# A relational graph network: fixed places of a quad's tiles in PSUM, counts beside the sums, means ahead of the weights, 448 nodes at a time

### What does this kernel compute?

```python
def _rgcn_layer(x, src, dst, edge_type, w_rel, root, bias):
    N = x.shape[0]
    seg = dst * NUM_REL + edge_type
    xs = x[src]
    sums = jax.ops.segment_sum(xs, seg, num_segments=N * NUM_REL)
    cnt = jax.ops.segment_sum(jnp.ones(seg.shape, x.dtype), seg, num_segments=N * NUM_REL)
    mean = (sums / jnp.maximum(cnt, 1.0)[:, None]).reshape(N, NUM_REL, -1)
    return jnp.einsum('nrd,rdo->no', mean, w_rel) + x @ root + bias

edge_type = jnp.argmax(msg[:, 16:-16], axis=1)        # msg: 200000 x 42
h = jax.nn.relu(_rgcn_layer(x, src, dst, edge_type, w_rel1, root1, b1))
out = _layernorm(x + _rgcn_layer(h, src, dst, edge_type, w_rel2, root2, b2))
```

### Which lines change?

Each tile of a quad gets a fixed place (start and width) in the window of its PSUM bank, so that no offset is read at run time; the window is 39 nodes, and planes of relations lie one after the other. The counts are an eleventh plane of the same bank and of the ring. The node step is a half lap of 448 nodes (7 octs of tiles) instead of a block of 128. The counts of a half are broadcast over the partitions by products with a selecting matrix, VectorE takes the reciprocal and multiplies the sums by it, and only then do the weights multiply the means: the ten relations and the root accumulate in one PSUM bank, with channels on the partitions. The result is turned back for the store. Edge types are turned through DRAM, and hidden rows and counts of layer 1 are kept in DRAM for layer 2. The diff, cut to its core:

```diff
-PER = 7
-TWIN = 14
-QWIN = 51
-RN = PER * P
+LAPS = 14
+HALVES = 2 * LAPS
+OCTS = 7
+HN = 448
+RN = 2 * HN
+START = (0, 5, 12, 19)
+WIDE = (13, 16, 18, 20)
+WN = 20
+TCOL = R * WN
+QWIN = START[3] + WIDE[3]
 # GpSimd
-            g_.memset(zero_b[:], 0.0).then_inc(consts_done, 1)
-            g_.memset(hit_typ[:], 0.0).then_inc(consts_done, 1)
...
+            for o in range(OCTS):
                 for j in range(GT):
                     gather(0, o, j, idx_t[:, o * GT + j:o * GT + j + 1])
+                if o == 0:
+                    g_.memset(eps[:], EPS).then_inc(consts_done, 1)
+                    g_.affine_select(out=sel[:], in_=sel[:], compare_op=ALU.not_equal, fill=1.0, base=0,
+                                     pattern=[[-1, R], [0, P]], channel_multiplier=1).then_inc(consts_done, 1)
+                    g_.memset(hit_typ[:], 0.0).then_inc(consts_done, 1)
+                    g_.memset(zero_b[:], 0.0).then_inc(consts_done, 1)
...
+                        pool.wait_ge(rows_saved, 16 * HALVES)
+                            pool.wait_ge(agg_ready[o], before)
+                            for j in range(GT - SHORT if is_(b, HALVES - 1) and o == OCTS - 1 else GT):
+                                gather(l, o, j, idx_s[:, par, o * GT + j:o * GT + j + 1])
 # TensorE
+                def aggregate(l, b, par, o, h):
+                    bank = ps_agg[(par + o) % 2][:, h, :]
+                    used = (R + 1 - l) * QWIN
+                    t_.matmul(bank[:, 0:used], lhsT=zero_b[:, 0:P], rhs=zero_b[:, 0:used], start=True, stop=False)
+                    sums = bank[:, 0:R * QWIN].rearrange("p (r n) -> p r n", n=QWIN)
+                    for j in range(4):
+                        jj = 4 * h + j
+                        lo, w = START[j], WIDE[j]
+                        ins = t_.matmul(sums[:, :, lo:lo + w], lhsT=rows[:, o, jj, :],
+                                        rhs=S[:, (par + o) % 2, jj, :].rearrange("p (r n) -> p r n", n=WN)[:, :, 0:w],
+                                        start=False, stop=(j == 3 and l == 1))
+                        if l == 0:
+                            t = o * GT + jj
+                            ins = t_.matmul(bank[:, R * QWIN + lo:R * QWIN + lo + w],
+                                            lhsT=hit_typ[:, par, t * R:t * R + P], rhs=hit[:, par, t, 0:w],
+                                            start=False, stop=(j == 3))
+                def spread(l, b, k, made, counts):
...
+                    else:
+                        pe.wait_ge(scaled[k - 1], made)
+                    for c in range(2):
+                        ins = t_.matmul(ps_bc[:, c, 0:n], lhsT=sel[:, 2 * k + c, :], rhs=cnt_b[:, 0:n],
+                                        start=True, stop=True)
+                    ins.then_inc(bc_ready[k], 1)
+                def transform(l, b, what, before, made, counts):
...
+                            ins = t_.matmul(ps_out[:, 0:n], lhsT=wall[l][:, r, :], rhs=mean[:, r, 0:n], start=False,
+                                            stop=(r == R - 1))
+                PIECES = {(1, 1): (0,), (2, 0): (1,), (2, 1): (2,), (3, 0): (3,), (3, 1): (4,)}
+                TYPES = {(3, 1): (-1, 0, 1), (4, 0): (2, 3), (4, 1): (4, 5), (5, 0): (6, 7), (5, 1): (8, 9)}
...
+                    for k in range(5):
+                        spread(l, b, k, n, HALVES * 16)
+                        transform(l, b, (-1, 0, 1)[:1] if k == 0 else (2 * k - 2, 2 * k - 1), HALVES - 1, n, HALVES * 16)
+                    transform(l, b, (8, 9), None, n, None)
+                    turn_back(b, n)
 # VectorE
+                def divide(l, b, par, k, before, made):
+                    n = nodes_of(b)
+                    two = ps_bc[:, :, 0:n]
+                    dve.wait_ge(bc_ready[k], made)
+                    v_.reciprocal(two, two).then_inc(rc_done[k], 1)
+                    dve.wait_ge(rc_done[k], made)
...
+                    v_.tensor_tensor(mean[:, 2 * k:2 * k + 2, 0:n], two, ring[:, 2 * k:2 * k + 2, par * HN:par * HN + n],
+                                     ALU.mult).then_inc(scaled[k], 1)
-                    v_.tensor_reduce(out=z_s[:, :], in_=prod[:, lo:hi, :].rearrange("p r o -> p o r"), op=ALU.add,
-                                     axis=AX.X).then_inc(red_done, 1)
 # ScalarE
+                    a_.activation(outT[:, 0:n], ps_out[:, 0:n], (ACT.Relu, ACT.Identity)[l], bias=bias[l][:, 0:1]
+                                  ).then_inc(outT_taken, 1)
-                            ins = a_.activation(prod[:, 2 + r, :], ps_y[q][:, c * C:(c + 1) * C], ACT.Copy,
-                                                scale=rc_s[:, r:r + 1])
```

More of the change, by code:

```diff
@@ L1092 @@
 NATF = (CHUNKS - 1) * P
[L1093 to L1096, removed]
+START = (0, 5, 12, 19)
[3 more added lines that the diff above has]
+QWIN = START[3] + WIDE[3]
+USED = (R + 1) * QWIN
+RING = RN + QWIN
+HE = HT * P
+NH = HN // 4
+ENDN = N - (HALVES - 1) * HN
+ENDE = E - (HALVES - 1) * HE
+ENDP = ENDE // HT
+ENDJ = ENDE - ENDP * HT
+SHORT = TPAD - TILES
+REALQ = -(-TILES // 4)
+assert 0 < ENDN <= HN and ENDN % 4 == 0 and TPAD >= TILES and SHORT < GT
 PE_ = mybir.EngineType.PE
@@ L1142, in gnn_kernel @@
         typ_taken = sem("typ_taken")
[L1144 to L1152, removed]
+        comb_saved = sem("comb_saved")
+        comb_in = sem("comb_in")
+        idx_a = sem("idx_a")
@@ new lines, in gnn_kernel @@
+        cnt_saved = sem("cnt_saved")
+        cnt_in = sem("cnt_in")
+        bc_ready = [sem(f"bc_ready{k}") for k in range(5)]
+        rc_done = [sem(f"rc_done{k}") for k in range(5)]
+        scaled = [sem(f"scaled{k}") for k in range(5)]
+        ring_zeroed = sem("ring_zeroed")
+        x_in_done = sem("x_in_done")
+        xt_turned = sem("xt_turned")
+        xt_ready = sem("xt_ready")
+        xt_in = sem("xt_in")
+        root_done = sem("root_done")
+        out_ready = sem("out_ready")
@@ L1232, in gnn_kernel @@
[L1232 to L1235, removed]
+        attr = sb("attr", [P, 2, HT, MSG])
+        amax = sb("amax", [P, HT])
+        ahit = sb("ahit", [P, HT, R])
+        typ_p = sb("typ_p", [P, HT])
+        typ_n = sb("typ_n", [HT, P])
+        idx_s = sb("idx_s", [P, 2, HT], U32)
+        rows = sb("rows", [P, OCTS, GT, C])
+        S = sb("S", [P, 2, GT, TCOL])
+        comb_b = sb("comb_b", [P, 2, HT])
@@ L1240, in gnn_kernel @@
[L1240 to L1252, removed]
+        x_in = sb("x_in", [NH, 4, C])
@@ L1253, in gnn_kernel @@
+        xt_s = sb("xt_s", [P, HN])
+        outT = sb("outT", [P, HN])
+        h_s = sb("h_s", [NH, 4, C])
+        z_s = sb("z_s", [NH, 4, C])
+        sq_s = sb("sq_s", [NH, 4, C])
+        o_s = h_s
+        stat = sb("stat", [NH, 4, 4])
+        ps_agg = [ps(f"ps_agg{q}", (P, 2, 512)) for q in range(2)]
+        ps_bc = ps("ps_bc", (P, 2, 512))
+        ps_out = ps("ps_out")
         ps_iota = ps("ps_iota")
-        ps_cnt = ps("ps_cnt")
-        ps_misc = ps("ps_misc")
-        tp_bank = [*ps_y, ps_misc]
+        tp_bank = [ps_agg[q // 2][:, q % 2, :] for q in range(4)]
@@ L1258, in gnn_kernel, with halves @@
         htab = table2[0:N, :]
-        def laps(eng, singly=1):
-            for start, end in [(0, 1), (1, LAPS - singly), *((n, n + 1) for n in range(LAPS - singly, LAPS))]:
+        hT_d = table1[0:P * 98, :].rearrange("(p a) c -> p (a c)", p=P)
+        cnt_d = table1[20000:20490, :].rearrange("(p a) c -> p (a c)", p=R)
+        typ_d = type_row.rearrange("g e -> (g e)")
+        def halves(eng, l, singly=1):
+            n = l * HALVES
+            for start, end in [(0, 1), (1, LAPS - singly), *((k, k + 1) for k in range(LAPS - singly, LAPS))]:
@@ L1263, in laps @@
                 if end - start == 1:
-                    yield start, start == 0, end == LAPS
-                else:
[L1266 to L1276, removed]
+                    for b in (2 * start, 2 * start + 1):
+                        yield b, n + b, n + b + 1, b % 2
+                else:
+                    with eng.Fori(n + 2 * start, n + 2 * end - 1, 2) as i:
+                        one = eng.snap(i + 1)
+                        yield i - n, i, one, 0
+                        yield i - (n - 1), one, eng.snap(i + 2), 1
@@ L1278, in bc, with is_ @@
+        def is_(b, what):
+            return isinstance(b, int) and b == what
         def bc(ap, n, w):
@@ L1306, in gather @@
+            def gather(l, o, j, at):
                 pool.indirect_dma_start(
-                    out=rows[:, slot, j, :], out_offset=None, in_=(x, htab)[l][:, :],
-                    in_offset=bass.IndirectOffsetOnAxis(ap=at, axis=0)).then_inc(rows_in[slot], 16)
+                    out=rows[:, o, j, :], out_offset=None, in_=(x, htab)[l][:, :],
+                    in_offset=bass.IndirectOffsetOnAxis(ap=at, axis=0)).then_inc(rows_in[o], 16)
             pool.wait_ge(idx_done, 1)
-            for o in range(PER):
+            for o in range(OCTS):
@@ L1323, in _ @@
                     if l:
```

(216 more changed lines are left out.)

999 lines of the change are left out of this document (464 added, 535 removed).

### What did one profiled run look like?

How to read it: one execution, slowest core, us unless ns; L and a number is a source line. 1 busy time by engine, 2 the same in 40 slices (tenths; PEclk the granted TensorE clock), 3 DMA queues, 4 the chain that set the end, 5 groups by cost and what they waited for, 6 DMA issues and landing times.

```text
span 3985.0 us, 57932 instructions
## 1 busy us (share of the span) xinstructions
PE 2239.4 (56%) x13845; PEld 2060.2 (52%) x13846; DVE 2119.9 (53%) x3980; ACT 980.1 (25%) x3133; POOL 2973.5 (75%) x3140
## 2 busy tenths in 40 slices
PE   3666666566565666665645555555555555555555
PEld 3655555555555555555544444444444444444444
DVE  6756555565665665565534444444444444444444
ACT  1222222222222222222212222222222222222222
POOL 7777777777777777777667777777777777777775
PEclk9777777777777777777767777777777777777777
DMA  5222222222222222222112222222222222222221
GB/s 115 82 77 77 76 78 75 77 76 77 76 77 76 77 76 76 77 76 64 51 57 63 63 63 63 62 63 63 63 63 62 63 63 62 63 63 61 63 62 48
DMA packets 206632, 275.68 MB, mean 69 GB/s; under 512 B 62732, under 2 KB 156428, under 8 KB 206444
## 3 DMA queue, kind: packets, MB, share of 16 engines
q0 software_dynamic: 100032, 205.07, 18.1%
q1 hardware_dynamic: 101534, 67.96, 5.9%
q10 hardware_dynamic: 4878, 0.86, 0.2%
HBM read 260.85 MB, written 12.80 MB: 69 GB/s over the span
## 4 chain that ended last, share of the span: by engine, by line
POOL 71%; issue 24%; PE 2%; DVE 1%; POOLq 0%; DMA 0%; ACT 0%; DVEq 0%; SPq 0%; ACTq 0%
POOL rows L1306 71%; PE ps_agg L1594 1%; DVE z_s L1894 1%; PE ps_agg L1590 0%; DVE S L1825 0%; PE ps_y L1620 0%; POOLq L1328 0%; ACT prod L1499 0%; DMA rows<-in_x_dram,idx_s 0%; POOLq L1330 0%; DVEq L1829 0%; DMA nat_s<-in_src_dram 0%; DVE ring L1851 0%; PE ps_y L1545 0%; DVE stats L1898 0%
## 5 line engine op out<-in xcount | busy, mean ns | idle before, releaser
L1306 POOL DMA_INDIRECT rows<-table,idx_s x1563 | 1479.2, 946 | 500.7 <-issue 476.3
L1306 POOL DMA_INDIRECT rows<-in_x_dram,idx_s x1507 | 1430.2, 949 | 459.5 <-issue 458.9
L1851 DVE TENSOR_TENSOR ring<-ps_agg,ring 128x510 f32 x784 | 541.2, 690 | 1626.1 <-PE ps_agg L1594 1622.1
L1590 PE MATMUL ps_agg<-zero_b 128*128 128x510 bf16 x784 | 426.4, 544 | 1642.1 <-DMA rows<-table,idx_s 707.4
L1594 PEld LDWEIGHTS ps_agg<-S,rows 128*128 128x128 f32 x6272 | 1309.0, 279 | 67.1 <-issue 0.2
L1594 PE MATMUL ps_agg<-S,rows 128*128 128x140 f32 x6272 | 1328.0, 378 | 0.0
L1590 PEld LDWEIGHTS ps_agg<-zero_b 128*128 128x128 bf16 x784 | 93.3, 119 | 1702.2 <-issue 1653.1
L1499 ACT ACTIVATE prod<-ps_y,rc_s 128x128 f32<-128x128 f32 x1960 | 528.3, 391 | 240.8 <-DVE rc_all L1876 119.0
L1894 DVE TENSOR_REDUCE z_s<-prod 128x128 f32<-128x1536 f32 (+1 forms) x196 | 553.9, 2826 | 12.5 <-ACT prod L1502 12.5
L1825 DVE TENSOR_TENSOR S<-ps_iota,comb_t 128x1120 f32<-128x1120 f32 x392 | 516.7, 1318 | 39.9 <-issue 31.3
L1458 ACT COPY idx_s<-idx_t 128x8 uint32 (+1 forms) x385 | 76.0, 197 | 1863.3 <-PE ps_agg L1594 1863.3
(11 more groups left out here) (111 smaller groups left out, 999.5 us busy)
## 6 DMA issues: line engine op xcount, KB each, us to landing
attr<-in_edge_attr_dram SPq DMA_DIRECT2D x97, 336.0 KB, 3.1
rows<-table,idx_s POOLq DMA_INDIRECT x1563
rows<-in_x_dram,idx_s POOLq DMA_INDIRECT x1507
x_in<-in_x_dram SPq DMA_DIRECT2D x97, 64.0 KB, 1.8
table<-h_s SPq DMA_DIRECT2D x97, 64.0 KB
x_in<-table SPq DMA_DIRECT2D x97, 64.0 KB, 1.8
prod<-in_x_dram SPq DMA_DIRECT2D x97, 64.0 KB
out_dram<-o_s SPq DMA_DIRECT2D x97, 64.0 KB
```

What stands on the lines that cost most here:

```text
L1306: pool.indirect_dma_start(out=rows[:, slot, j, :], out_offset=None, in_=(x, htab)[l][:, :], in_offset=bass.IndirectOffsetOnAxis(ap=at, axi ...
L1590: t_.matmul(ps_agg[h][:, 0:QCOL], lhsT=zero_b[:, 0:P], rhs=zero_b[:, 0:QCOL], start=True, stop=False)
L1851: v_.tensor_tensor(win, ps_agg[h][:, 0:QCOL].rearrange("p (n r) -> p r n", r=R), win, ALU.add).then_inc(agg_taken, 1)
```

### What were the times without the change?

| | us |
|---|---|
| median of 3 runs (lowest, highest) | 3986.59 (3985.82, 3986.73) |
| the profiled execution: its own time, its span | 3986.8, 3985.0 |
| GpSimd busy (all 3126 gathers and some constants) | 2973.5 |
| TensorE products busy / weight loads busy | 2239.4 / 2060.2 |
| VectorE busy / ScalarE busy | 2119.9 / 980.1 |
| start of the first gather | 11.77 |
| memsets on GpSimd ahead of it: zero_b 128x512, hit_typ 128x416 | 0.52, 0.43 |
| start and duration of the last gather | 3958.62, 0.95 |

### What was expected?

GpSimd's row gathers were taken as the bound, about 3907 of 3985 us, all kept. 3986.6 + 2 (head) + 6 (between layers) + 9 (end) gave about 4004, taken as 4006 us, 8 in 10 between 3988 and 4060.

### Faster or slower?

Run time went up by 2.8%.

The changed kernel takes 4095.1 us (median, 4094.13 to 4097.39) against 3985.94 us: a ratio of 1.0275, 95% interval 1.0264 to 1.0287. It is slower by 109 us, where 20 us were forecast.

What follows compares the result with a forecast made beforehand.

Steps and rivals of the forecast that it cites:

- work in the middle: Matrix and vector work between the gathers: making it cheaper was said to buy nothing, since every gather stays.
- the head: Before the first gather, 11.8 us: constants on GpSimd cost about 3 us, shorter row operations may give part back; +2 us.
- the wait between the layers: GpSimd's wait for the stored hidden rows, 24.4 us before: forecast at some 30 us, +6.
- the tail: After the last gather, 25.4 us before: forecast at 34 us, +9.
- the five pieces: At both ends: broadcast counts, reciprocal, multiply over 808 columns, about 1.0 us per vector operation, some 2.7 us each, 13.5 together.
- the last products: At both ends after the sums: the last two transforms, evacuation and turning back, 4 us.
- the normalisation: At the kernel's end, in place of storing: a longer normalisation, 10 us.
- the forecast's older work: Ahead of the finishing work at both ends: a few microseconds of work still left from before.
- gave it 2 us: Allowance for a slower reciprocal, 3.8 ns a column from two small rows: total taken as 4006 instead of about 4004 us.
- the landing and the last sums: At both ends: the last gathered rows landing and their sums, 5 us.
- storing the last rows: Between the layers, as the last step of that end: 3 us.
- heavier risk: Upward: ten reciprocals at the two ends add 20 to 25 us, and VectorE may hold up gathers in every half.

### Why was the prediction wrong?

**The bound was right.** The forecast held that GpSimd's gathers set the pace, that work in the middle is free, and that only the head, the wait between the layers and the tail count. The gathers' issue gaps are 951.8 us after and 951.9 before, and 99.6 of the 110.1 us by which the profiled span grew lie in that wait (24.4 to 74.5 us) and the tail (25.4 to 75.0 us). The direction was right, and so was the place. These two ends were forecast at 30 and 34 us; they took 74.5 and 75.0. Of the 85.5 us between, 43.6 lie in the five pieces that finish the last half, 24.5 in the work left over at the last gather, and the other 17.4 in the last products, the normalisation and the store (the forecast's older work is taken as what its sums leave for it, 4.5 and 1.5 us).

**The size of the pieces was wrong, and this is the main cause.** At each end the last half is finished in five pieces, each of which broadcasts counts, takes their reciprocal and multiplies the sums by it. The forecast priced a reciprocal of 808 columns like an addition, 1.0 us, and five pieces at 13.5 us. The reciprocal took 5.22 us, and the five pieces 35.6 us between the layers and 35.0 us in the tail; the multiply beside it took the 1.0 us that was forecast. The two reciprocals in the profile before, 216 ns for 10 columns and 182 ns for 1, had pointed to 3.8 ns a column; the forecast named that and gave it 2 us. The measured slope is 6.1 ns. With the reciprocals of all halves cut to two columns, which leaves the division out, the kernel's ratio to the one before fell from 1.0275 to 1.0111, so they hold 60% of the loss. With the reciprocals of the last half of each layer alone cut it was 1.0143, the largest single share. The Trainium skill, "VectorE: DVE Perf Modes", section "Walkthrough: the 8-slice pipeline in each mode", says that VectorE's reciprocal is an iterative divide with a repeat count of 8. It gives no time for it. In the trace here the reciprocal takes 5.3 times as long as a multiply of the same shape (5756 against 1092 ns for 896 columns), which fits a step that is repeated; no run here shows the count.

**The backlog was missing.** The forecast let 5 us pass between the last gather and the five pieces for the landing and the last sums, and a few for older work. It took 21.9 us between the layers and 18.6 us in the tail. The reciprocals of the half before the last run in the 30 us ahead of the last gather, and TensorE, whose broadcasts for the next piece stand ahead of the sums, waits for them: 14.0 us busy of 31. Sums of the last half and weight products of the half before are then left for the time behind the gather. With just those reciprocals cut to two columns TensorE was busy 29.6 of 31 us, this step took 8.5 us instead of 21.9, and the ratio was 1.0214 instead of 1.0275. With the reciprocals of all halves cut the wait between the layers fell by 39.7 us, no more than the last two halves give (27.5 and 13.8 us), so in the middle a slow VectorE was harmless here; at the end of a layer it was not. That was the argument "work in the middle is free" carried too far: the work that runs beside the last gathers is not.

**The store was mis-sized.** 3 us were allowed for storing the last rows between the layers; it took 10.8 us, and 10.9 us in the tail. The last half has 404 nodes, laid out as 101 partitions of 2 KB, and its store kept one of 16 DMA engines busy (share 0.06). Issued as 96 and 5 partitions it took 2.6 us, and the ratio was 1.0223 instead of 1.0275. The Trainium skill, "DMA: Bandwidth & Descriptors", section "Why a DMA increments its semaphore by 16 and not by 1", says that a transfer is split over the largest number of engines up to 16 that divides the slowest dimension of both sides. The trace agrees: 101 is prime, and a share of 0.06 is one engine of 16.

**Half of the feared risk came true.** The forecast's heavier risk was that the ten reciprocals at the two ends add 20 to 25 us, and that VectorE holds up the gathers in every half. The first came, at twice the size: ten reciprocals of 5.2 us where 1.0 us was priced are 42 us. The second did not: VectorE rose to 81% busy, but no wait of GpSimd for a buffer shows.

**The small terms.** The head was forecast at +2 us. Its parts came out near nothing: the first gather starts 1.3 us later (13.11 for 11.77 us), the constants between two gathers take 2.8 us, and the first 56 gathers give 4.4 us back (1020 for 1099 ns each). The forecast held the other gathers to be as long as before; they took 4.9 us more in layer 1 (952 for 949 ns each) and 5.8 us more in layer 2 (950 for 946). In the five kernels made from the changed one the gathers of layer 2 took between 945 and 950 ns, so a difference of this size is not shown to come from the change, and its cause is open.

With all reciprocals cut to two columns and the last store issued as 96 and 5 partitions the ratio was 1.0069: the two are three quarters of the loss. The rest is some 26 us, of which 14 us lie at the two ends, 12 of them in the tail. There the five pieces took 18.2 us with TensorE at a granted clock of 0.58, between the layers 9.7 us at 1.00, a difference of 8.5 us; how much of the 12 us is this and how much the coarser last half costs by itself stays open. The other 12 us are neither located nor tested.

### What carries over to other kernels?

In a kernel that one engine bounds, add up what stands behind that engine's last piece of work, and also what runs beside its last pieces: queues that hide a slow neighbour in the middle leave its backlog at the end. Price a reciprocal from a row of its own and not from an addition, and look whether it can be taken on fewer columns: here the ten rows of counts were first spread over 128 partitions and ten planes, and then divided. Dividing first was not tried. Look at the remainder of a new tile size: 404 nodes gave a store with a prime number of partitions.

### What was not expected of the hardware?

A reciprocal on VectorE took 6.1 ns a column (5756 ns for 896 columns, 5216 for 808), a multiply of the same shape 1092 and 1000 ns. A store of 101 partitions of 2 KB took 10.8 us at a DMA share of one engine in 16, the same bytes as 96 and 5 partitions 2.6 us. The granted clock differed between stretches with the same work: in the tail's five pieces TensorE was busy 15.4 of 35.0 us and the clock was 0.50, the 1.2 GHz level, and four products with the weights took 3.06 us; between the layers, with all reciprocals cut to two columns, TensorE was busy 9.3 of 9.7 us at a clock of 1.00, and the same four took 1.62 us. The busy share of a stretch alone does not tell its clock: ahead of layer 1's last gather, with only the reciprocals of the half before the last cut, TensorE was busy 29.6 of 31.0 us at 0.65.
